# A table of rotations made once and gathered, epsilon inside the aggregated statistics, and the gate's product on GpSimd

**Profiler page.** The page is one execution under the profiler, slowest core; times in us unless marked ns, Lnnn a source line. Parts: engine busy times, 40 slices in busy tenths (PEclk is TensorE's granted clock), DMA queues, the critical chain, the costliest instruction groups (busy, mean ns, idle before and its releaser), DMA issues.

```text
span 1737.1 us, 43357 instructions
## 1 busy us (share of the span) xinstructions
PE 1495.8 (86%) x17176; PEld 1014.0 (58%) x17176; DVE 1295.6 (75%) x3389; ACT 684.9 (39%) x1311; POOL 768.0 (44%) x1125
## 2 busy tenths in 40 slices
PE   3399998999889999899889999899998998899245
PEld 1166666676557665566657665566566666577133
DVE  6589898777987688867987589866887679865431
ACT  2443453434534343434534444343524345342121
POOL 3545655435463355534463354533553344633300
PEclk8699998899988898999898898889989899898556
DMA  6000110100110010100110010100111001100100
GB/s 197 29 8 26 33 45 17 44 14 23 38 38 23 14 48 17 38 17 23 41 35 24 17 47 9 40 23 16 46 18 40 14 23 38 35 14 8 27 13 4
DMA packets 66441, 53.03 MB, mean 31 GB/s; under 512 B 32816, under 2 KB 60096, under 8 KB 66240
## 3 DMA queue, kind: packets, MB, share of 16 engines
q1 hardware_dynamic: 40992, 43.76, 8.0%
q0 software_dynamic: 25248, 6.49, 2.3%
HBM read 32.12 MB, written 17.87 MB: 29 GB/s over the span
## 4 chain that ended last, share of the span: by engine, by line
PE 45%; DVE 23%; POOL 12%; issue 11%; ACT 6%; DMA 1%; SPq 1%; POOLq 0%; DVEq 0%; ACTq 0%
PE ps L783 5%; PE ps L791 5%; PE ps L726 3%; PE ps L728 3%; PE ps L729 3%; PE ps L777 2%; PE ps L804 2%; DVE big L1594 2%; POOL rs L531 2%; DVE qkt L1429 2%; PE ps L1011 2%; PE ps L1023 2%; PE ps L736 2%; PE ps L988 1%; PE ps L874 1%
## 5 line engine op out<-in xcount | busy, mean ns | idle before, releaser
L531 POOL TENSOR_TENSOR rs<-ve,nhalf 128x1 f32<-128x1 f32 x192 | 122.2, 637 | 331.4 <-DVE ve L1364 331.2
L726 PE MATMUL ps<-Whl,zT 128*128 128x512 f16 x512 | 203.0, 396 | 36.0 <-DVE t L1467 19.3
L574 POOL TENSOR_TENSOR gate<-gate,rec 128x512 f32<-128x512 f32 x64 | 67.3, 1052 | 306.9 <-DVE rec L1439 306.7
L728 PE MATMUL ps<-Whl,zT 128*128 128x512 f16 x512 | 202.3, 395 | 0.0
L729 PE MATMUL ps<-Whl,zT 128*128 128x512 f16 x512 | 202.3, 395 | 0.0
L791 PE MATMUL ps<-qkt 32*128 32x128 f32 x2048 | 169.1, 306 | 0.2
L783 PE MATMUL ps<-Wo_s,ogT 128*128 128x256 f32 x512 | 165.1, 479 | 3.8 <-DVE ogT L1446 3.8
L791 PEld LDWEIGHTS ps<-qkt 32*128 32x128 f32 x2048 | 142.4, 207 | 17.1 <-issue 12.0
L1124 ACT ACTIVATE qk_e<-qk_e,w_max 128x512 f32<-128x512 f32 x128 | 91.6, 715 | 116.0 <-DVE qk_e L1408 78.1
L783 PEld LDWEIGHTS ps<-Wo_s,ogT 128*128 128x128 f32 x512 | 119.8, 242 | 30.0 <-DVE ogT L1446 4.1
L1396 DVE TENSOR_REDUCE qk_max<-ps 128x16 f32<-128x512 f32 x128 | 87.5, 684 | 49.5 <-PE ps L736 49.3
(11 more groups left out here) (325 smaller groups left out, 3579.7 us busy)
## 6 DMA issues: line engine op xcount, KB each, us to landing
xt<-in_L_attn_x_dram SPq DMA_DIRECT2D x64, 128.0 KB, 3.4
out_dram<-ob SPq DMA_DIRECT2D x64, 128.0 KB, 1.7
x_rows<-x SPq DMA_DIRECT2D x64, 128.0 KB, 2.4
mod_b<-mod_rows SPq DMA_DIRECT2D x8, 640.0 KB, 4.1
mod_f<-mod_rows SPq DMA_DIRECT2D x8, 384.0 KB, 4.8
Wf<-in_L_ffn_w_dram SPq DMA_DIRECT2D x2, 1024.0 KB, 9.4
mod_a<-mod_rows SPq DMA_DIRECT2D x8, 256.0 KB, 3.6
big<-in_L_wmod_dram SPq DMA_DIRECT2D x1, 1536.0 KB
```

The lines of the kernel that those rows point to most:

```text
L531: pool.tensor_tensor(dst, src, nhalf[0:dst.shape[0], :], ALU.pow).then_inc(done, 1)
L726: pe.matmul(ps[:, bank, :], zT[:, i % 2, 0, c, :], Whl[:, 0, c, nn], start=(first and c == 0), stop=False)
L728: pe.matmul(ps[:, bank, :], zT[:, i % 2, 0, c, :], Whl[:, 1, c, nn], start=False, stop=False)
```

**Timings so far.**

- time, median of 3 runs: 1731.41 us (1728.47 to 1738.88)
- the profiled execution, its own time: 1738.86 us
- its span: 1737.1 us
- granted clock of TensorE, mean: 0.875
- busy: TensorE: 1495.8 us, 86%
- busy: VectorE: 1295.6 us, 75%
- busy: GpSimd: 768.0 us, 44%
- busy: ScalarE: 684.9 us, 39%
- chain that ended last: TensorE 45%, VectorE 23%, GpSimd 12%, issue 11%, ScalarE 6%
- GpSimd's 128x512 product of gate and reciprocals (L574): 1052 ns each, x64
- ScalarE's 128x512 tanh and copies in one stretch (L1132, L1129): 679 and 585 ns each
- VectorE's angles of the first routed block: from 319.0 us to ScalarE's sine at 322.4 us
- VectorE's copies of the cosine (L1689): 402 ns each, x16

**Task.**

```python
vp = _ln(x, in_ln_w, in_ln_b) @ W_in
v, p = jnp.split(vp, 2, axis=-1)
q = softmax(_ln(x, q_ln_w, q_ln_b) @ Wq + bq);  k = softmax(_ln(x, ...) @ Wk + bk)   # per head
k = (1.0 - smear) * k + smear * k_prev
attn = jnp.tril(jnp.einsum('bhid,bhjd->bhij', q / s, k / s) * mask)
norm = 1.0 / (attn.sum(axis=-1) + ATTN_EPS)
o = jnp.einsum('bhij,bhjd->bhid', attn * norm[..., None], v)
out = _ln(jax.nn.silu(p) * o @ W_out, out_ln_w, out_ln_b)
...
# routed block: the k-1 best tokens of each sequence
x_sel, pos_sel = x[bidx, sel_idx], position_ids[bidx, sel_idx]
q = rope(heads(hn @ wq), pos_sel);  kk = rope(heads(hn @ wk), pos_sel)
x1 = x_sel + softmax(q @ kk / sqrt(hd) + m_sel) @ v @ wo
x2 = x1 + gelu(rmsnorm(x1, ln2) @ w1) @ w2
```

**Change tried.** The gate: ScalarE now does three passes, the tanh, a copy of p into SBUF and the tanh plus one; GpSimd multiplies the two. The denominators wait for the copy and no longer for the product. The statistics: each record of `bn_stats` gets a constant third group, of count 0, mean 0 and a squared sum of 256 times epsilon, so that `bn_aggr` returns the variance with epsilon in it, and the addition that followed is gone. The rotations: in the first sequence VectorE and ScalarE make cosine, cosine, minus sine and sine of all 4096 positions in three pieces; the table is stored to DRAM, and each routed block gathers its 127 rows where it gathered positions before. In VectorE's order the hook of 4i-1 stands behind the keys' subtraction and a layernorm's aggregation, and the hook of 4i behind the first masking of the scores.

```diff
+            for n in range(4):
+
+                clink(pool.memset(bn1[:, n, 6:8], 0.0))
+                clink(pool.memset(bn1[:, n, 8:9], D * LN_EPS))
+            clink(pool.memset(fbn[:, 6:8], 0.0))
+            clink(pool.memset(fbn[:, 8:9], D * LN_EPS))
...
                 pool.tensor_tensor(qz, zcum, qT, ALU.mult).then_inc(qz_ready, 1)
+                pool.wait_ge(sigmoid_ready, t + 1)
+                after(pool, gateT_psum, t)
+                pool.tensor_tensor(gate[:], tanh_p[:], p_sb[:], ALU.mult).then_inc(gate_ready, 1)
                 hook(4 * i)
...
-                pool.indirect_dma_start(pos_i[0:K, :], None, pos_rows, off(ap=idx_m[0:K, :], axis=0)
-                                        ).then_inc(s["pos_loaded"], 16)
+                if b == 0:
+                    pool.wait_ge(s["trig_stored"], 16)
+                pool.indirect_dma_start(trig[0:K, :, :].rearrange("p n d -> p (n d)"), None, trig_rows,
+                                        off(ap=idx_m[0:K, :], axis=0)).then_inc(s["trig_loaded"], 16)
...
                 pe.wait_ge(qz_ready, t + 1)
-                pe.wait_ge(gate_ready, t + 1)
+                pe.wait_ge(tanh_ready, t + 1)
                 for g in range(G):
...
-                act.activation(tanh_p[:], ps[:, 5, :], ACT.Tanh, scale=p_half[:, 0:1]).then_inc(tanh_ready, 1)
+                act.activation(tanh_p[:], ps[:, 5, :], ACT.Tanh, scale=p_half[:, 0:1])
+                act.activation(p_sb[:], ps[:, 5, :], ACT.Copy).then_inc(tanh_ready, 1)
+                act.wait_ge(tanh_ready, t + 1)
+                act.activation(tanh_p[:], tanh_p[:], ACT.Identity, bias=ones_f[:, 0:1]).then_inc(sigmoid_ready, 1)
...
+                if first and i == 4:
+                    rotations()
+
+            def rotations():
+
+                act.wait_ge(s["ang_ready"], 1)
+                src = ang.rearrange("p n (j d) -> p n j d", d=8)
+                act.activation(table[:, :, 0, :], src[:, 1], ACT.Sin)
+                act.activation(table[:, :, 1, :], src[:, 1], ACT.Sin)
+                act.activation(table[:, :, 3, :], src[:, 0], ACT.Sin)
+                act.activation(table[:, :, 2, :], src[:, 0], ACT.Sin, scale=-1.0).then_inc(s["trig_ready"], 1)
...
-                    act.wait_ge(s["ang_ready"], b + 1)
-                    act.activation(trig[kk, :, :], ang[kk, :, :], ACT.Sin).then_inc(s["trig_ready"], 1)
...
                 dve.memset(pad[:], 0.0)
-                link(dve.bn_aggr(mv[:, k, :], bn1[:, n, :]))
-                dve.tensor_scalar(ve[:, k:k + 1], mv[:, k, 1:2], LN_EPS, None, ALU.add).then_inc(ready, 1)
+                dve.bn_aggr(mv[:, k, :], bn1[:, n, :]).then_inc(ready, 1)
...
-            def gating(t):
-
-                dve.wait_ge(tanh_ready, t + 1)
-                after(dve, gateT_psum, t)
-                dve.scalar_tensor_tensor(gate[:], tanh_p[:], 1.0, ps[:, 5, :], ALU.add, ALU.mult
-                                         ).then_inc(gate_ready, 1)
...
             def tail_a(b, i):
                 dve.wait_ge(y_psum, b * NT + i + 1)
-                step(dve.bn_stats(bn1[:, 1, :], ps[:, 1, 0:D]))
+                step(dve.bn_stats(bn1[:, 1, 0:6], ps[:, 1, 0:D]))
...
+                dve.wait_ge(var3, b * NT + i + 1)
...
-            def tail_g(i):
+            def tail_g(b, i):
+                dve.wait_ge(var4, b * NT + i + 1)
...
                 b1, i1 = (b, i - 1) if i else (b - 1, NT - 1)
                 b3, i3 = (b, i + 3) if i < NT - 3 else (b + 1, i + 3 - NT)
 
-                if i > 0:
-                    hook(4 * i - 1)
                 if more:
                     softmax_a(t + 1, 1)
                 if ahead:
@@ -1523,16 +1541,18 @@
                 if ahead:
                     sync()
                     ln_1b()
+                if i > 0:
+                    hook(4 * i - 1)
                 key_sums(t, i)
-                if first and 3 <= i < 3 + DC:
-                    scale_rest(i - 3)
-                hook(4 * i)
-                gating(t)
-
+                if first and 1 <= i < 4:
+                    angles(i - 1)
+                if first and 4 <= i < 4 + DC:
+                    scale_rest(i - 4)
                 dve.wait_ge(scores_a, t + 1)
                 after(dve, sums_ready, t)
                 dve.tensor_tensor(probs[:, 0:2].rearrange("p r g i -> p r (g i)"), ps[:, 2:4, :],
                                   mask[:, 0:2].rearrange("p r g i -> p r (g i)"), ALU.mult).then_inc(probs_a, 1)
+                hook(4 * i)
                 if more:
...
+
+            def angles(n):
+                fl = flink
+                if n == 0:
+                    dve.wait_ge(s["scattered"], 16)
+                    fl(dve.tensor_copy(pos_f[:], pos_i[:]))
+                    fl(dve.tensor_tensor(ang[:, 0, :].rearrange("p (j d) -> p j d", d=8),
+                                         pos_f[:, :, None].to_broadcast([P, PT, 8]),
+                                         inv_f[:, None, :].to_broadcast([P, PT, 8]), ALU.mult))
+                    step(dve.tensor_scalar(kq[:, 0, :], ang[:, 0, :], 1.0 / TWO_PI, ROUND_MAGIC, ALU.mult, ALU.add))
+                    step(dve.tensor_scalar(kq[:, 1, :], ang[:, 0, :], 1.0 / TWO_PI, 0.25, ALU.mult, ALU.add))
+                    step(dve.tensor_copy(ang[:, 1, :], ang[:, 0, :]))
+                    sync()
+                    step(dve.tensor_scalar(kq[:, 1, :], kq[:, 1, :], ROUND_MAGIC, None, ALU.add))
+                if n == 1:
+                    sync()
+                    fl(dve.tensor_scalar(kq, kq, -ROUND_MAGIC, None, ALU.add))
+                    c1 = 6.28125
+                    c2 = float(np.float32(round((TWO_PI - c1) * 2 ** 21) / 2 ** 21))
+                    for cc in (c1, c2, TWO_PI - c1 - c2):
+                        fl(dve.scalar_tensor_tensor(ang, kq, -cc, ang, ALU.mult, ALU.add))
+                if n == 2:
+                    fl(dve.tensor_scalar(ang[:, 1, :], ang[:, 1, :], float(np.pi / 2), None, ALU.add))
+                    lim = float(np.nextafter(np.float32(np.pi), np.float32(0)))
+                    dve.tensor_scalar(ang, ang, lim, -lim, ALU.min, ALU.max).then_inc(s["ang_ready"], 1)
...
-                    fl(dve.bn_aggr(fmv[kk, :], fbn[kk, :]))
-                    dve.tensor_scalar(fve[kk, 0:1], fmv[kk, 1:2], LN_EPS, None, ALU.add).then_inc(s["fvar"], 1)
+                    dve.bn_aggr(fmv[kk, :], fbn[kk, :]).then_inc(s["fvar"], 1)
...
-                if part == "hnT":
-
-                    dve.wait_ge(s["pos_loaded"], (b + 1) * 16)
-                    fl(dve.tensor_copy(pos_f[kk, :], pos_i[kk, :]))
-                    fl(dve.tensor_scalar(ang[kk, 0, :], inv_f[kk, :], pos_f[kk, 0:1], None, ALU.mult))
-                    fl(dve.tensor_scalar(kq[kk, 0, :], ang[kk, 0, :], 1.0 / TWO_PI, ROUND_MAGIC, ALU.mult, ALU.add))
-                    fl(dve.tensor_scalar(kq[kk, 1, :], ang[kk, 0, :], 1.0 / TWO_PI, 0.25, ALU.mult, ALU.add))
-                    fl(dve.tensor_scalar(kq[kk, 1, :], kq[kk, 1, :], ROUND_MAGIC, None, ALU.add))
-                    fl(dve.tensor_scalar(kq[kk, :, :], kq[kk, :, :], -ROUND_MAGIC, None, ALU.add))
-                    fl(dve.tensor_copy(ang[kk, 1, :], ang[kk, 0, :]))
-                    c1 = 6.28125
-                    c2 = float(np.float32(round((TWO_PI - c1) * 2 ** 21) / 2 ** 21))
-                    for cc in (c1, c2, TWO_PI - c1 - c2):
-                        fl(dve.scalar_tensor_tensor(ang[kk, :, :], kq[kk, :, :], -cc, ang[kk, :, :], ALU.mult, ALU.add))
-                    fl(dve.tensor_scalar(ang[kk, 1, :], ang[kk, 1, :], float(np.pi / 2), None, ALU.add))
-                    lim = float(np.nextafter(np.float32(np.pi), np.float32(0)))
-                    dve.tensor_scalar(ang[kk, :, :], ang[kk, :, :], lim, -lim, ALU.min, ALU.max
-                                      ).then_inc(s["ang_ready"], 1)
...
-                    dve.wait_ge(s["trig_ready"], b + 1)
-                    for n in range(2):
-                        fl(dve.tensor_copy(cos2[kk, n, :], trig[kk, 1, :]))
-                    fl(dve.tensor_scalar(nsin[kk, :], trig[kk, 0, :], -1.0, None, ALU.mult))
+                    dve.wait_ge(s["trig_loaded"], (b + 1) * 16)
                     dve.wait_ge(s["qkv_psum"], b + 1)
                     qk = ps[kk, 6, :].rearrange("p (h n d) -> p h n d", n=2, d=8)
                     bc = [K, 2 * FH, 8]
                     dve.tensor_tensor(rA[kk].rearrange("p h n d -> p h (n d)"),
                                       ps[kk, 6, :].rearrange("p (h d) -> p h d", d=FD),
-                                      cos2[kk, None, :, :].rearrange("p o n d -> p o (n d)").to_broadcast([K, 2 * FH, FD]),
+                                      trig[kk, None, 0:2, :].rearrange("p o n d -> p o (n d)").to_broadcast([K, 2 * FH, FD]),
                                       ALU.mult)
-                    dve.tensor_tensor(rB[kk, :, 0, :], qk[:, :, 1, :], nsin[kk, None, :].to_broadcast(bc), ALU.mult)
```

(65 more changed lines are left out.)

**Estimate beforehand.** TensorE was taken to bound the kernel where the change acts. Gains of 18 us (gate wait), 20 us (earlier work), 10 us (clock) and 3 us (serial end) gave 1731 - 51 = 1680 us; predicted 1682 us, range 1650 to 1715 us.

**After the run.** Change in run time: -1.0%.

The changed kernel took 1715.43 us (median of 4 runs, 1712.18 to 1717.55) against 1732.01 us before (4 runs). The ratio is 0.9898, 95% interval 0.9863 to 0.9933: 1.0% faster, where 1682 us and a range from 1650 to 1715 us had been forecast. The profiled execution has a span of 1714.6 us at a mean granted clock of 0.889. The execution profiled before was the slowest of its four, so the two spans differ by 22.5 us and the medians by 16.6.

A forecast was written before the change was run, and what follows sets the result against it.

The forecast's parts named there:

- 41 of its 51 us: TensorE's waits in the forecast gain: 18 us gate wait, 20 us earlier work, 3 us serial end; the clock excluded.
- TensorE bounds the slots: Between 290 and 1640 us TensorE is busy 1223.58 of 1350 us, leaving about 126 us of idle time to win.
- they fit in its idle time: GpSimd's 64 further products, about 1.05 us each, fit in its 306.7 us of waiting before the multiplication with the reciprocals.
- gets some 130 us back: VectorE, relieved of gate product, tanh wait, epsilon additions and routed blocks' angles, less the table's cost, regains some 130 us.
- another 20 us from masks, softmax and tails that come earlier: TensorE gains 20 us because masks, softmax and tails come earlier once VectorE has time back.
- the way to the other side: GpSimd's product and ScalarE's passes delay gate transpose and key copy about 1 us in 64 slots; late hooks; near 1750 us.
- the 36.5 us wait as mostly gone: Denominators' 36.5 us wait for VectorE's gate product mostly goes, half turning into the wait for qz: 18 us won.
- 3 us from the serial end: At the serial end, TensorE is busy 45.22 of 97 us and angles stand in a chain; 3 us won.
- 10 us from a higher clock: TensorE's granted clock, 0.89 between 290 and 1640 us, rises with fewer pauses, giving 10 us.

**Why the prediction was wrong.**

**The main cause.** The change holds two gains and two losses. Epsilon in the statistics and the table of rotations together made the kernel 3.15% faster (1677.89 us, ratio 0.9685, 0.9646 to 0.9724, in the kernel that has only them). The gate's move to GpSimd, with ScalarE's two extra passes, and the new order of VectorE's hooks each gave about 1% back: with only the gate put back on VectorE and the rest kept the ratio was 0.9788, with only the order put back 0.9797, with both moves in place 0.9898 and, measured again, 0.9891. The losses add: 0.9788 times 0.9797 over 0.9898 is 0.969, and 0.9685 was measured. The forecast of 1682 us had all four parts as gains or as free. On one chip the changed kernel took 1713.56 us and the kernel with table and epsilon alone 1677.89 us, so the two moves cost 36 us. In TensorE's time without a product, where the forecast had put 41 of its 51 us, nothing was won: 241.3 us before, 246.0 us after. The waits ahead of the denominators shrank by 48.6 us (56.2 to 7.6), but TensorE waited 51.6 us longer for small results of the routed block, for the gate ahead of its transpose and for the copy of the keys. The steps that failed are the room for GpSimd's products in its idle time and the 20 us from work that was to come earlier; both follow.

**Right: TensorE bounds the slots, and VectorE's time is worth something to it.** The forecast gave VectorE 130 us back, of which 51 us should reach the end. The table and epsilon alone brought 55 us (1733.38 to 1677.89), while VectorE's busy time fell by 51.8 us (1295.6 to 1243.8). How much of it VectorE's relief brought stays open: the table also took 13 of 31 loads of function tables from ScalarE, 1.28 us each or 16.7 us, which the forecast did not count. The start of the normalised row of a routed block (hn) shows where. The kernel before, the kernel after, and the kernel with only table and epsilon; count, min/median/max ns, first and last start:

```profile
L1667 DVE TENSOR_SCALAR hn<-hs,frs x8: 353/805/807, 314.1 to 1657.5; 127x256 f32<-127x256 f32 x8
```

```profile
L1711 DVE TENSOR_SCALAR hn<-hs,frs x8: 343/346/353, 321.2 to 1635.3; 127x256 f32<-127x256 f32 x8
```

```profile
L1713 DVE TENSOR_SCALAR hn<-hs,frs x8: 353/808/816, 320.5 to 1595.9; 127x256 f32<-127x256 f32 x8
```

From the first to the last of these, seven sequences took 1343.4 us before, 1314.1 us after, and 1275.4 us with table and epsilon alone: 191.9, 187.7 and 182.2 us each.

**Wrong: "they fit in its idle time".** The forecast read GpSimd's 306.7 us of waiting ahead of its product with the reciprocals as room for 64 more products. The sum is right, but it is an average over slots, and in the slot where a routed block gathers its rows GpSimd has no such room. Its instructions there, in the kernel with the gate on GpSimd and the old order of hooks (1704.72 us, ratio 0.9797):

```profile
685.51 1.25 POOL L578 TENSOR_TENSOR qkt<-qkt 128x512 f32<-128x512 f32 x1
686.73 1.26 POOL L581 TENSOR_TENSOR gate<-tanh_p,p_sb 128x512 f32<-128x512 f32 x1
688.18 2.85 POOL L642 DMA_INDIRECT trig<-trig_rows,idx_m  x1 [0.20 <-issue]
691.34 2.55 POOL L644 DMA_INDIRECT mrow<-_ffn_attention_mask_dram,idx_m  x1 [0.30 <-issue]
693.91 1.07 POOL L587 TENSOR_TENSOR gate<-gate,rec 128x512 f32<-128x512 f32 x1
```

The first row is qz. The gate's product stands between it and the two gathers, which start 1.42 us behind qz; with the gate on VectorE they start 0.20 us behind it. TensorE stood 2.85 us for that last product, at 695.12 us. Its waits ahead of the gate's transpose are 14.6 us in this kernel and 4.4 us with the gate on VectorE. All of TensorE's time without a product grew from 212.1 us (1676.4 - 1464.3) to 224.3 us (1692.6 - 1468.3, its fastest execution). The rest of it is spread over waits for VectorE's small results, such as onehot (5.7 to 10.6 us), and no run here separates those, nor GpSimd's product from ScalarE's two extra passes. The product also took 1.296 us and not 1.05 us: the forecast had taken its price from the product with a broadcast second operand. On VectorE it took 0.677 us. The Trainium skill, GPSIMD Engine Reference, section 3.1 (Elementwise — side-by-side cycle accounting), has a float32 tensor_tensor of 2048 elements a row 1.96 times slower on GpSimd than on VectorE. This case comes near it, with 1.296 over 0.677, or 1.9, for 512 elements and not quite the same instruction: VectorE's added one, multiplied and read p from PSUM.

**Too high: VectorE "gets some 130 us back".** Without the 24.6 us of waiting, the forecast's own terms of work come to 109 us (43.3 + 39.3 + 32 - 6), and VectorE's busy time fell by 80. Part of the rest is that other instructions on VectorE grew. The aggregations with a third group took 48.9 us instead of 45.2, and the table 10 us instead of 6. In the output of the routed block, the product fj and the sum yo took 3.2 and 3.4 us before and 8.8 and 9.1 us in the changed kernel.

**Wrong: "another 20 us from masks, softmax and tails that come earlier".** The order of the hooks was counted as part of a gain, and it was a loss of 1%. The changed kernel, in the slot that scores the routed block:

```profile
738.42 1.05 PE L806 MATMUL ps<-qkt 32*128 32x128 f32 x13
739.40 0.66 PE L855 MATMUL ps<-ident,qkt 128*128 128x128 f32 x4
739.51 1.22 DVE L1553 TENSOR_TENSOR stage<-ps,mask 128x1024 f32<-128x1024 f32 x1 [4.16 <-PE ps L806]
...
740.65 1.20 DVE L1734 SCALAR_TENSOR_TENSOR big<-ps,msel 127x1016 f32<-127x1016 f32 x1
...
743.34 2.44 ACT L1251 ACTIVATE big<-big,smx 127x127 f32<-127x127 f32 x8 [5.96 <-DVE smx L1739]
...
745.68 0.57 ACT L1182 ACTIVATE k_nat<-ps 128x512 f32<-128x512 f32 x1
...
746.31 2.62 PE L969 MATMUL ps<-qkfT 32*127 32x127 f32 x16 [2.38 <-ACT k_nat L1182]
```

VectorE stood idle for 4.16 us until the linear attention's scores came, and only then masked the routed scores (L1734), for which its place used to be in that idle time. ScalarE's eight exponentials wait for it, and in ScalarE's fixed order they stand ahead of the copy of the keys, for which TensorE waits. That is 2.4 us a sequence, 16.7 us in all. With the hook of 4i alone put back, ahead of the first masking, it is 2.5 us, VectorE's wait ahead of the first masking falls from 97 to 29 us, and the ratio from 0.9891 to 0.9785. The wait for onehot falls with it, from 17.1 to 6.4 us. The wait for thr does not: that kernel kept 27.0 us of it and lost nothing by it against the full old order (0.9797).

**Right in kind: the way to the other side.** The forecast named the later transpose of the gate, the later copy of the keys and the later hooks as the danger, with 1750 us and a chance of 0.06. All three stand in the trace. Together they took 36 us, and what it had wrong is the weight. The copy of the keys was late by the order of the hooks and not by ScalarE's two extra passes: with those passes gone and the new order kept, the wait was still 16.7 us.

**Partly right: "the 36.5 us wait as mostly gone".** It did go, and the wait for qz did not grow by half of it but shrank from 19.7 to 7.6 us. But 12.4 us is all that the gate's place on VectorE costs once the table has taken the angles away from ahead of it, so the forecast credited the gate's move with a gain that belonged to the table. The order of hooks cures the same waits of 3.9 us behind the angles: on the kernel before, alone, it gave a ratio of 0.9881 (0.9823 to 0.9938).

**Wrong: "3 us from the serial end".** From the last hn to the end of the span are 79.6 us before, 79.3 us after and 80.5 us with table and epsilon alone. The angles of the last block ran from 1657.9 to 1661.1 us beside TensorE's projections of queries, keys and values, which began at 1659.04 and 1662.61 us, so nothing waited for them. And the first hn, behind the sequence in which the table is made, came 7.1 us later (314.1 to 321.2 us). The forecast had put down 6 us of VectorE for the table and no price on the path; no run here shows what else stands in those 7.1 us.

**Too small: the clock.** The forecast had 10 us from a higher clock. TensorE's same 17176 products took 1495.8 us before and 1468.6 us after, at a mean granted clock of 0.875 and 0.889. Some of these 27.2 us are the chance of the execution profiled before, whose own time lay 6.9 us above the median of its kernel (1738.86 against 1732.01 us); on the chip of the last runs the executions of the kernel before ranged from 1725.67 us at 0.885 to 1751.58 us at 0.865. In the kernel with table and epsilon alone they took 1464.3 us at 0.893 and its idle time was 212.1 instead of 241.3 us. Of that kernel's shorter span about half is idle time and half the faster products.

**What to carry to other kernels.**

Idle time of an engine is room for new work only in the slots where it occurs: look at the slot in which that engine also does its rare, long work (here two gathers that held GpSimd for 2.85 and 2.55 us), and at what stands behind it in its fixed order. Where two streams share in-order engines, a side stream's piece is cheap where the engine would wait anyway; moved behind that wait, it delays every engine that needs its result, and all that stands behind those. When a change has several parts, take each out by itself: a part that helps the old kernel (the order, 1.2%) can cost as much in the new one, after another part has cured what it helped.

**What the runs showed of the hardware.**

VectorE's very small instructions can take as long as GpSimd's large ones. The 127x8 `kq<-ang` took 170 ns in the last block, where GpSimd was idle, and 1184 ns in the median; at 712.50 us in the kernel before it ended (713.69) with GpSimd's product qz, which ran from 712.41 for 1.25 us. Likewise `hn` (127x256) took 353 ns at the least and 805 ns in the median, and 346 ns in the kernel after. A clearer case are the two instructions fj and yo of the routed block's output, a product and a sum of 127x256 elements. In the changed kernel they ran beside GpSimd's qz and gate products:

```profile
410.41 1.27 POOL L578 TENSOR_TENSOR qkt<-qkt 128x512 f32<-128x512 f32 x1
410.66 1.31 DVE L1764 TENSOR_TENSOR fj<-y 127x256 f32<-127x256 f32 x1
411.65 1.44 POOL L581 TENSOR_TENSOR gate<-tanh_p,p_sb 128x512 f32<-128x512 f32 x1
412.00 1.37 DVE L1765 TENSOR_TENSOR yo<-yo,fj 127x256 f32<-127x256 f32 x1
```

Their medians there are 1301 and 1372 ns. With the gate back on VectorE they are 416 and 424 ns, and with the hook of 4i back in its old place 394 and 424 ns. The Trainium skill, GPSIMD Engine Reference, section 1 (Specifications), says that GpSimd's path to SBUF is shared with VectorE, with contention when VectorE is in a mode that uses two ports or reads two SBUF inputs; the timing of these rows agrees, and no run here isolated the port.
